# The last feed-forward of a four-layer kernel: integer gate and up planes scaled on the way out of PSUM, instead of split float weights

**Trace summary.** One profiled execution on the slowest core, in us unless ns is written; L12 is line 12 of the kernel. 1 busy time (PEld: TensorE's weight loads), 2 busy tenths in 40 slices (PEclk: granted clock), 3 DMA queues, 4 the chain that ended last, 5 costly groups with the idle time before them and its releaser, 6 DMA issues.

```text
span 4207.6 us, 62985 instructions
## 1 busy us (share of the span) xinstructions
PE 3712.3 (88%) x21602; PEld 1850.4 (44%) x21602; DVE 2792.1 (66%) x4493; ACT 2269.8 (54%) x3911; POOL 1909.4 (45%) x1578
## 2 busy tenths in 40 slices
PE   3889998889888779999999999999999975867899
PEld 2344443223322345555555555555555542443344
DVE  4444345664675468888888888988888866566322
ACT  4533224455455466667666666766676644453222
POOL 4600000000000348787777878777777774463000
PEclk9999987899888899999999999999999997898999
DMA  3200011001100100000000000000000010012000
GB/s 104 63 6 1 1 31 16 1 2 26 27 7 4 40 12 1 25 13 25 13 20 18 4 25 10 25 13 20 18 7 24 1 49 15 23 46 76 29 10 20
DMA packets 62919, 91.62 MB, mean 22 GB/s; under 512 B 12406, under 2 KB 36489, under 8 KB 62597
## 3 DMA queue, kind: packets, MB, share of 16 engines
q1 hardware_dynamic: 61928, 86.94, 7.2%
q10 hardware_dynamic: 672, 0.59, 0.1%
HBM read 73.85 MB, written 6.85 MB: 19 GB/s over the span
## 4 chain that ended last, share of the span: by engine, by line
PE 62%; DVE 14%; issue 8%; ACT 6%; POOL 3%; DMA 1%; DVEq 0%; ACTq 0%; POOLq 0%; SPq 0%
PE psum L329 13%; PE psum L331 13%; PE psum L330 13%; PE psum L1563 3%; DVE arena L1725 3%; PE psum L1536 2%; PE psum L2670 2%; PE psum L2658 2%; PE psum L2666 2%; PE psum L2627 2%; PE psum L1547 2%; DVE x L2352 1%; PE psum L2649 1%; PE psum L1532 1%; ACT xn L218 1%
## 5 line engine op out<-in xcount | busy, mean ns | idle before, releaser
L329 PE MATMUL psum<-xt_hi,arena 128*128 128x512 f16 (+2 forms) x2272 | 875.0, 385 | 31.1 <-DVE arena L588 9.1
L330 PE MATMUL psum<-xt_lo,arena 128*128 128x512 f16 (+2 forms) x2272 | 873.4, 384 | 0.0
L331 PE MATMUL psum<-xt_hi,arena 128*128 128x512 f16 (+2 forms) x2272 | 872.9, 384 | 0.0
L2453 POOL TENSOR_TENSOR arena<-arena 128x1024 f16<-128x1024 f16 x256 | 515.4, 2033 | 49.5 <-DVE arena L2264 32.3
L329 PE MATMUL psum<-arena 128*128 128x512 f16 (+1 forms) x1152 | 421.8, 370 | 61.2 <-DVE arena L3081 19.6
L1725 DVE TENSOR_REDUCE arena<-psum 128x1 f32<-128x512 f32 (+3 forms) x608 | 366.4, 655 | 162.8 <-PE psum L1536 161.8
L1676 ACT ACTIVATE arena<-psum 128x512 f32<-128x512 f32 x576 | 320.1, 598 | 285.0 <-PE psum L1547 187.4
L331 PE MATMUL psum<-arena 128*128 128x512 f16 (+1 forms) x1152 | 421.9, 370 | 0.0
L330 PE MATMUL psum<-arena 128*128 128x512 f16 (+1 forms) x1152 | 421.9, 370 | 0.0
L1481 POOL TENSOR_TENSOR rs<-sd,epsc 128x1 f32<-128x1 f32 x15 | 8.1, 540 | 830.0 <-DVE sd L1773 830.0
L329 PEld LDWEIGHTS psum<-xt_hi,arena 128*128 128x128 f16 (+1 forms) x2272 | 224.8, 99 | 279.8 <-issue 17.3
(11 more groups left out here) (354 smaller groups left out, 7532.5 us busy)
## 6 DMA issues: line engine op xcount, KB each, us to landing
arena<-m_wi SPq DMA_DIRECT2D x64, 320.0 KB, 2.9
arena<-m_wo SPq DMA_DIRECT2D x32, 256.0 KB, 2.6
arena<-arena SPq DMA_DIRECT2D x90, 64.0 KB, 2.6
x<-L_attn_x SPq DMA_DIRECT2D x4, 1024.0 KB, 5.2
out<-x SPq DMA_DIRECT2D x4, 1024.0 KB, 4.4
arena<-gate_wT SPq DMA_DIRECT2D x16, 224.0 KB, 2.5
arena<-up_wT SPq DMA_DIRECT2D x16, 224.0 KB, 2.5
arena<-down_wT SPq DMA_DIRECT2D x14, 256.0 KB, 2.6
```

The costliest lines, as they stand in the source:

```text
L329: nc.tensor.matmul(out, lh, rh, start=start, stop=False)
L330: nc.tensor.matmul(out, lh, rl, start=False, stop=False)
L331: return nc.tensor.matmul(out, ll, rh, start=False, stop=stop)
L2453: nc.gpsimd.tensor_tensor(m4_ar[:, q], heads[q].broadcast_to([P, HG, P]), m4_le.unsqueeze(1).broadcast_to([P, HG, P]), ALU.mult).then_inc( ...
```

**Timings so far.**

| | value |
|---|---|
| median of 3 runs | 4206.14 us (4204.48 to 4207.98) |
| profiled execution, its own time | 4209.37 us |
| span of the profile | 4207.6 us |
| PE busy in the span | 3712.3 us (88%) |
| DVE / ACT / POOL busy | 2792.1 / 2269.8 / 1909.4 us |
| chain that ended last, by engine | PE 62%, DVE 14%, issue 8%, ACT 6% |

**Computes.**

```python
def dequant_gptq(qweight, scales, zeros, groupsize):     # 4 groups of 128 rows for gate and up
    q = qweight[k // PACK, :] >> (k % PACK * 4)[:, None] & 15
    z = zeros[:, n // PACK] >> (n % PACK * 4)[None, :] & 15
    s = scales.astype(jnp.float32)
    zp = (z.astype(jnp.float32) + 1.0) * s
    g = k // groupsize
    return q.astype(jnp.float32) * s[g] - zp[g]
gate = x2 @ Wg                                           # 512 -> 1376
up = x2 @ Wu                                             # 512 -> 1376
inter = gate * jax.nn.sigmoid(gate) * up
out = (inter @ Wd).astype(jnp.float16)                   # 1376 -> 512
x = x + _layernorm(out, axis=-1)
```

**Patch.** Gate and up weights are no longer scaled and split before the product. Their planes hold the small integers q - (z + 1), which fp16 holds exactly, so a gate or up block takes two matmuls for each 128-channel chunk (high and low plane of the activations) in place of three. As the scale differs from chunk to chunk, each chunk has its own accumulation in its own PSUM bank (a ring of six banks), and leaves PSUM with the scale applied: ScalarE takes chunks 0 and 2, VectorE adds chunks 1 and 3 to them, GpSimd adds the two halves. The down product keeps its two planes and its three matmuls, but its steps for one group (four of them after each block) are issued among the blocks of the next group; the last group's steps follow at the end. The hidden planes are double. All 19 pieces of weights are made among the steps of the L3 attention: a gate or up piece needs one subtraction in four parts, a down piece three GpSimd operations. The layer norm's reciprocal root moves from ScalarE and VectorE to GpSimd's power. The final store is cut into six. The generic feed-forward functions (`pe_ffn`, `act_ffn`, `dve_ffn` and the group helpers), used by this stage alone, are removed; some semaphores are renamed. Lines of "..." mark what is left out.

```diff
         A7 = 64080
-        g7h = carve(A7, [KT, FW3], F16)
-        g7l = carve(A7 + 11264, [KT, FW3], F16)
-        u7h = carve(A7 + 2 * 11264, [KT, FW3], F16)
-        u7l = carve(A7 + 3 * 11264, [KT, FW3], F16)
+        g7 = carve(A7, [KT, FW3], F16)
+        u7 = carve(A7 + 11264, [KT, FW3], F16)
+        d7h = carve(A7 + 2 * 11264, [F3, C], F16)
+        d7l = carve(A7 + 3 * 11264, [F3, C], F16)
         q7 = carve(A7 + 45056, [2, WIDE7], I32)
-        q7f = carve(A7 + 57344, [WIDE7], F16)
-        w7 = carve(A7 + 60416, [WIDE7], F32)
-        z7 = carve(A7 + 66560, [WIDE7], F16)
-        s7 = carve(A7 + 69632, [WIDE7], F16)
-        hid7h = carve(0, [F3, GW], F16)
-        hid7l = carve(11264, [F3, GW], F16)
...
+        q7f = [carve(A7 + 57344, [WIDE7], F16), carve(144976, [WIDE7], F16)]
+        w7 = carve(A7 + 60416, [2, C], F32)
+        sc7h = carve(128592, [2 * F3 * KT], F16)
+        sc7 = carve(128768, [2, F3, KT], F32)
+        z7 = carve(A7 + 66560, [2, WIDE7], F16)
+        s7 = carve(148048, [2, C], F16)
+        hid7h = carve(0, [2, F3, GW], F16)
+        hid7l = carve(22528, [2, F3, GW], F16)
         sg7 = carve(45056, [2, GW], F32)
         hd7 = carve(49152, [2, GW], F32)
         y7 = carve(53248, [2, C], F16)
+        acc7 = [carve(55296, [2, 2, GW], F32), carve(136784, [2, 2, GW], F32)]
         sh7 = sb("sh7", [P, 1], I32)[:, :]
         zw7 = carve(64080, [172], I32)
...
-        EARLY7 = 4
-        BLOCK7 = [max(EARLY7, 2 * c + 2) for c in range(len(blocks7))]
-        BESIDE7 = [(4,), (5,), (6,), (7,), (8,), (9,), (10, 11), (12, 13), (14, 15), (16, 17), (18,)]
+        EARLY7 = GU7 + 11
...
 
         def sp_out(sp):
             xout = A["out"].rearrange("b (t p) c -> p (b t) c", p=P)
-            for q in range(4):
-                if stop > 1:
-                    sp.wait_ge(x_new, (stop - start - yb - 1) * NT + (q + 1) * 4)
-                else:
-                    sp.wait_ge(xt_ok, 2 * NT)
-                sp.dma_start(xout[:, q * 4:(q + 1) * 4, :], x[:, q * 4:(q + 1) * 4, :]).then_inc(x_out, 16)
-            sp.wait_ge(x_out, 64)
+            for a, b in ((0, 4), (4, 8), (8, 12), (12, 14), (14, 15), (15, 16)):
+                sp.wait_ge(x_new, (stop - start - yb - 1) * NT + b)
+                sp.dma_start(xout[:, a:b, :], x[:, a:b, :]).then_inc(x_out, 16)
+            sp.wait_ge(x_out, 96)
 
         def pool_consts(pool, ch):
...
-            early = [(i, n) for i in range(EARLY7) for n in range(3 * KT)]
+            early = [(i, n) for i in range(EARLY7) for n in range(KT if i < GU7 else 3)]
...
-                        if n == 0:
-                            add("w_open", i)
+                        if i == 0 and n == 0:
+                            add("w_open", 0)
+                        if i >= GU7 and n == 2:
+                            add("w_high", i)
                         add("w_part", i, n)
-                        if n == 2 * KT - 1:
-                            add("w_high", i)
+                        if n == 0 and i + 1 < EARLY7:
+                            add("w_open", i + 1)
...
                     n = f[0]
-                    cols, high, low = early7(u, n)
-                    if n < KT:
+                    if n == 0:
+                        pool.wait_ge(q7_done, u + 1)
+                        pool.wait_ge(z7_in[u % 2], zeros_in7(u))
+                    if u < GU7:
+                        cols, plane = early7(u, n)
+                        v = nc.gpsimd.tensor_tensor(plane, q7f[u % 2][:, cols], z7[:, u % 2, cols], ALU.subtract)
+                        if n == KT - 1:
+                            v.then_inc(w_eff, 1)
+                    else:
+                        rows, view, high, low = part7(u)
+                        word = view(q7f[u % 2])
                         if n == 0:
-                            pool.wait_ge(q7_done, u + 1)
-                            pool.wait_ge(z7_in[u % 2], 32 * (u // 2 + 1))
-                        less[n] = ch.mark(nc.gpsimd.tensor_tensor(q7f[:, cols], q7f[:, cols], z7[:, cols],
-                                                                  ALU.subtract))
-                    elif n < 2 * KT:
-                        ch.wait(less[n - KT])
-                        v = nc.gpsimd.tensor_tensor(w7[:, cols], q7f[:, cols], s7[:, cols], ALU.mult)
-                        if n == 2 * KT - 1:
-                            v.then_inc(w7_f, 1)
-                    else:
-                        pool.wait_ge(w7_h, u + 1)
-                        v = nc.gpsimd.tensor_tensor(low, w7[:, cols], high, ALU.subtract)
-                        if n == 3 * KT - 1:
-                            v.then_inc(w7_l, 1)
+                            less[u] = ch.mark(nc.gpsimd.tensor_tensor(word, word, view(z7[:, u % 2]), ALU.subtract))
+                        elif n == 1:
+                            ch.wait(less[u])
+                            nc.gpsimd.tensor_tensor(view(w7[:, u % 2]), word, view(s7[:, u % 2]),
+                                                    ALU.mult).then_inc(w_eff, 1)
+                        else:
+                            low7(pool, u)
                 elif what == "add":
                     pool.wait_ge(y_norm, r + 1)
...
                 elif what == "w_open":
                     act.wait_ge(w7_o, u + 1)
-                    if u:
-                        act.wait_ge(w7_f, u)
-                    nc.scalar.activation(q7f, q7[:, u % 2, :], ACT.Copy, scale=WS).then_inc(q7_done, 1)
+                    if u >= 2:
+                        act.wait_ge(w_eff, W7 + u - 1)
+                    rows, view, _, _ = part7(u)
+                    nc.scalar.activation(view(q7f[u % 2]), view(q7[:, u % 2]), ACT.Copy,
+                                         scale=1.0 if u < GU7 else WS).then_inc(q7_done, 1)
                 elif what == "w_high":
...
         def sp_l3_ffn(sp):
             sp.wait_ge(y_norm, Y5 + 2 * NT)
             sp.wait_ge(z7_moved, 96)
+            sp.dma_start(sc7h, A["scales7"]).then_inc(z7_moved, 16)
             for i, (m, c, rows) in enumerate(pieces7):
-                name = mats7[m][0]
+                qw = A[("L3_ffn_gate_qweight", "L3_ffn_up_qweight", "L3_ffn_down_qweight")[m]]
                 if i >= 2:
                     sp.wait_ge(q7_done, i - 1)
-                qw = A[f"L3_ffn_{name}_qweight"]
-                sc = A[f"L3_ffn_{name}_scales"]
                 if m < 2:
                     at, w = blocks7[c]
                     for k in range(KT):
                         src = qw[16 * k:16 * k + 16, at:at + w].unsqueeze(1).broadcast_to([16, 8, w])
                         sp.dma_start(q7[:, i % 2, k * w:(k + 1) * w], src).then_inc(q7_in[i % 2], 16)
+                else:
+                    src = qw[16 * c:16 * c + rows, :].unsqueeze(1).broadcast_to([rows, 8, C])
+                    sp.dma_start(q7[0:rows * 8, i % 2, 0:C], src).then_inc(q7_in[i % 2], 16)
+                if i >= 2:
+                    sp.wait_ge(w_eff, W7 + i - 1)
+                if m < 2:
                     zs = zeros7_gu[m * KT:(m + 1) * KT, at // 2:(at + w) // 2].unsqueeze(0).broadcast_to([P, KT, w // 2])
-                    ss = sc[:, at:at + w].unsqueeze(0).broadcast_to([P, KT, w])
-                    zd = z7[:, 0:KT * w].bitcast(F32).rearrange("p (k n) -> p k n", k=KT)
-                    sd7 = s7[:, 0:KT * w].rearrange("p (k n) -> p k n", k=KT)
+                    zd = z7[:, i % 2, 0:KT * w].bitcast(F32).rearrange("p (k n) -> p k n", k=KT)
+                    sp.dma_start(zd, zs).then_inc(z7_in[i % 2], 16)
                 else:
-                    o = half7(i)
-                    src = qw[16 * c:16 * c + rows, :].unsqueeze(1).broadcast_to([rows, 8, C])
-                    sp.dma_start(q7[0:rows * 8, i % 2, o:o + C], src).then_inc(q7_in[i % 2], 16)
-                    zs = zeros7_d[c:c + 1, :].broadcast_to([P, C // 2])
-                    ss = sc[c:c + 1, :].broadcast_to([P, C])
-                    zd = z7[:, o:o + C].bitcast(F32)
-                    sd7 = s7[:, o:o + C]
-                if i:
-                    sp.wait_ge(w7_f, after7(i))
-                sp.dma_start(zd, zs).then_inc(z7_in[i % 2], 16)
-                sp.dma_start(sd7, ss).then_inc(z7_in[i % 2], 16)
+                    sp.dma_start(z7[:, i % 2, 0:C].bitcast(F32),
+                                 zeros7_d[c:c + 1, :].broadcast_to([P, C // 2])).then_inc(z7_in[i % 2], 16)
+                    sp.dma_start(s7[:, i % 2], A["L3_ffn_down_scales"][c:c + 1, :].broadcast_to([P, C])).then_inc(z7_in[i % 2], 16)
...
+            for t in (g7, u7):
+                nc.vector.memset(t[:, :, INTER:FW3], 0.0).then_inc(w_lo, 1)
+            for t in (d7h, d7l):
+                nc.vector.memset(t[96:P, F3 - 1, :], 0.0).then_inc(w_lo, 1)
+            nc.vector.tensor_scalar(sc7.rearrange("p a b c -> p (a b c)"), sc7h, 1.0, None, ALU.mult).then_inc(w_lo, 1)
+
         def high7(act, i):
             n, view, high, low = part7(i)
```

(236 more changed lines are left out.)

136 lines of the change are left out of this document (23 added, 113 removed).

**Effect.** The edit saved 2.4% of the run time.

The kernel after takes 4106.57 us (median of 4 runs, 4104.14 to 4111.13), against 4207.06 us for the kernel before in the same comparison: a ratio of 0.9757, 95% interval 0.9736 to 0.9778. It is faster by about 100 us. The prediction was 4147 us, range 4115 to 4188: the right direction, but the gain is larger than the range allowed.

What follows compares the result with a forecast made beforehand. The prediction took TensorE as the limit in three of the L3 feed-forward's four groups, and starved behind weights in the first. Its terms, -75 - 28 + 12 + 3 + 30 - 1 = -59 us, gave 4147 us, range 4115 to 4188.

Steps and rivals of the forecast that it cites:

- 352 fewer matmuls, 75 us: L3 feed-forward: 352 of the stage's 1584 matmuls go, 75 us less at 0.214 us each.
- The 28 us in which TensorE starved behind the weights: First group of the L3 feed-forward: about 130 matmuls lost waiting for weights; making them earlier saves 28 us.
- 12 us lost again in the first eleven blocks: L3 feed-forward blocks with only 16 matmuls: other engines set the pace, 4.5 against 3.4 us, 12 us lost in all.
- 3 us in the ring: Later blocks of the L3 feed-forward: ring waits may cost 3 us more.
- the forecast's own terms (3.5 us of VectorE, 3.8 of GpSimd): Per feed-forward block: VectorE's four evictions and hidden product 3.5 us; GpSimd's two sums and a low plane 3.8 us.
- 30 us more in the L3 attention: L3 attention: opening weights in nearly every step adds two microseconds in most, some at the drain: 30 us.
- 1 us at the end: End of the kernel: a smaller last store saves 1 us.
- Slower, at 4240 us, if VectorE paced the later blocks and the weights the attention: Later blocks at 7.6 us each (53 us) and attention 85 us longer: about 4240 us; chance of slower 0.04.

**Why the prediction was wrong: the attention's new work was charged at the old price.**

The main cause of the gain is the feed-forward itself: from its first gate matmul to its last matmul it fell from 371.6 to 277.9 us, 93.7 us of the 100 us. Of these, 75.5 us are its 352 fewer matmuls at 0.2146 us each, and 18.2 us are time in which TensorE stood still or ran at the lower clock (31.7 us before, 13.5 us after). Each step of the prediction, judged:

- **352 fewer matmuls, 75 us: right.** The stage before ran at 0.2146 us a matmul wherever it had its operands, and the later blocks after do the same (234 in 50 us). With the third matmul of each chunk put back and all else as after, the stage took 66.3 us longer; the rest of the 75.5 us went into gaps that the first eleven blocks of the kernel after have.
- **The 28 us in which TensorE starved behind the weights: right in kind, 3.7 us short.** 1584 matmuls at 0.2146 us are 339.9 us, so the stage before lost 31.7 us; 13.1 us of that were one wait for GpSimd's last down plane. About 6 us were no wait for weights: 29 matmuls, 12 of them right behind that wait, ran at the lower level of the granted clock, 0.43 us apart, against 7 in the stage after. The forecast left the clock out.
- **12 us lost again in the first eleven blocks and 3 us in the ring: right in sum, with two prices too low.** The stage after lost 277.9 - 1232 x 0.2146 = 13.5 us. The forecast was 4.5 us for a block without output steps; it takes 4.45 us. That figure was taken above the forecast's own terms (3.5 us of VectorE, 3.8 of GpSimd), and its closeness is partly luck: VectorE's hidden product measured 1.29 us in place of 0.69 and GpSimd's sums 1.48 in place of 1.27. The blocks with output steps hide the evictions: with a group's output steps all moved behind the next group's blocks, a block took 4.8 us with VectorE busy 9.95 of 10 us, and the stage 53 us longer.
- **30 us more in the L3 attention: wrong, and the step that failed.** It grew by 2.5 us from first to last output (3.7 us without the first two of its fifteen intervals, which vary by 3 us between kernels with the same steps), and the way from there to the feed-forward shrank by 1.2 us: 1 to 3 us in place of 30. The prediction took the difference between old steps with and without weights (27.6 us for three steps with one piece, 8.0 us for the one without opening or splitting) and charged it to nearly every new step. But the old steps paid that difference already. With no weights made (GpSimd filled the planes with constants instead, ahead of these steps) the last ten intervals of the attention took 81.6 us, against 92.9 before and 95.6 after. So the old pieces cost 11.3 us there and the new ones 14.0: 3.8 us for each of about three, and 1.2 us for each of about twelve. What counts is the price of a new piece, and a new piece differs in two ways. A gate or up piece has 4 GpSimd operations of 0.84 us, where the old ones had 12 of 0.91 us. And it is opened one piece ahead: with each piece opened only when it is used, the opening, two GpSimd operations and the addition to `x` formed one chain again, and the attention grew by 7.8 us in a single run (5.6 us without those first two intervals). GpSimd's weight work grew from 43 us (48 operations of 0.91 us) to 64.5 us (26.4 + 3 x 12.7 us), of which the last pieces ran on behind the last output, and still fitted its gaps, mostly: GpSimd's sum of work was no measure of the step.
- **1 us at the end: 2.3 us.** Right in kind; how much of it is the smaller store was not measured.
- **Slower, at 4240 us, if VectorE paced the later blocks and the weights the attention:** neither happened. (With the forecast's other terms kept, these two come to about 4252 us.) VectorE is busy for 44 of 50 us in the later blocks, so the margin there was thin, but TensorE has no gap.

The other rows of the sum come to -89 us as forecast and -96 us as measured (-93.7 and -2.3), so they were 7 us short together; the attention alone was 27 to 29 us off. A further 8.6 us between the two profiles lie ahead of the attention, in stages that are the same in both. In the seven profiled kernels, which share them, that part took 3650.9 to 3676.5 us, so it can't be counted as a gain of the change.

Moving the down weights into the attention was worth it by much: with the eleven down pieces made beside the first blocks, the attention and the way from it to the feed-forward became 7 us shorter and the feed-forward 37 us longer. The kernel took 40 us more, of which 11 us lay ahead of the attention's first output. The first blocks took 3.3 us more each: in a block seen closely VectorE had 2.7 us of work for the piece and stood another 2.3 us until GpSimd had finished an earlier piece's plane, while TensorE waited for VectorE to empty PSUM banks (35.0 us in all, 11 times). By the same count of the last ten intervals (99.0 us with the late opening), opening a piece early saves 0.3 of the 2.6 us by which a piece became cheaper. How much comes from having fewer operations was not measured by itself.

**What to carry to other kernels.**

Price moved work by what it costs where it goes, in the form that it has there: take the stage's length without any such work as the base, and don't charge a step's difference again that the old kernel already pays. Where one engine must do many short evictions, spread another engine's independent work among them: here 44 output steps a group among the next group's blocks were worth 53 us. And compare two profiles stage by stage from marks that both have, since stages that the change leaves alone can differ by more than an effect that one is looking for.

**What the runs showed of the hardware.**

VectorE's product of two fp32 operands in SBUF has two durations in the kernel after: 0.69 us (19 of 44), or 1.74 us (25 of 44) when GpSimd is at work. VectorE, then GpSimd (start, us):

```profile
3856.01 1.74 DVE L3222 SCALAR_TENSOR_TENSOR arena<-arena 128x512 f32<-128x512 f32 x1 [0.76 <-POOL arena L3284]
...
3860.46 0.69 DVE L3222 SCALAR_TENSOR_TENSOR arena<-arena 128x512 f32<-128x512 f32 x1
```
```profile
3854.71 2.49 POOL L3284 TENSOR_TENSOR arena<-arena 128x512 f32<-128x512 f32 x2
3857.16 1.60 POOL L3294 TENSOR_TENSOR arena<-arena 128x512 f16<-128x512 f32 x1
...
3860.58 1.70 POOL L3284 TENSOR_TENSOR arena<-arena 128x512 f32<-128x512 f32 x1 [0.15 <-DVE arena L3214]
```

The product that starts among running GpSimd operations takes 1.05 us longer; where the product starts first, it takes 0.69 us and GpSimd's sum 1.70 in place of 1.27 us. The evictions, with one operand in PSUM, keep to 734 to 753 ns throughout. The prediction had taken 0.69 us for the product; the mean was 1.29 us. By the Trainium skill, SBUF — State Buffer, section "Who interferes with whom", a VectorE instruction with two SBUF inputs contends with a GpSimd instruction that reads SBUF, and the one that comes second blocks; the trace agrees, with 1.74 against 0.69 us on one side and 1.70 against 1.27 us on the other.
